# A decoder layer on one core: the two int8 roundings moved from VectorE to ScalarE

## The edit

ACT does the two roundings as `Identity(x * inv + bias)`, with the constant 1.5 * 2**23 in a new tile of one column. DVE keeps the three steps that make the scale and its inverse; its tile's overwriting now waits for ACT's reading. On ACT the rounding of the attention output stands ahead of the first four copies of keys, and the rounding of x1 at the end of the iteration.

```diff
+        plus_round = sb("plus_round", [P, 1])
...
+            def rounded(dst, src, inv, step, done, t):
+
+                act.wait_ge(step, t.n * 3 + 3)
+                activate(dst[:], src, ACT.Identity, bias=plus_round[:], scale=inv[:]).then_inc(done, 1)
...
                     activate(e_exp[:], ps_c[:, 0:EXPERTS], ACT.Exp, bias=neg_max[:], accum_out=e_sum[:])\
                         .then_inc(S["exp_route"], 1)
+                if live(i, 3):
+                    rounded(o_round, mix2[:].rearrange("p h d -> p (h d)"), o_inv, S["o_quant"], S["oint_ready"], c)
                 if live(i, 1):
                     keys_out(a_, 0, range(ROW_HEADS))
                     out_of(flat(attn_t), ps_a[:, 0:DIM], S["attn_t_mm"], S["attn_t_sb"], a_)
...
                 if live(i, 0):
                     out_of(v_sum[:, t.slot], ps_a[:, 0:HEAD_D], S["vsum_mm"], S["vsum_sb"], t)
+                if live(i, 1):
+                    rounded(x_round, x1[:], x_inv, S["x_quant"], S["xint_ready"], a_)
...
+            g.memset(plus_round[:], ROUND)
...
-            def quantised(src, mx, sc, inv, rnd, t, step, done):
+            def scales(src, mx, sc, inv, t, step):
...
                 v.reciprocal(inv[:], sc[:]).then_inc(step, 1)
-                yield
-                dve.wait_ge(step, at + 3)
-                v.tensor_scalar(rnd[:], src, inv[:], ROUND, ALU.mult, ALU.add).then_inc(done, 1)
                 yield
...
                 free(dve, S["x1bp_ready"], t.n)
+                free(dve, S["xint_ready"], t.n)
                 v.tensor_scalar(x1[:], resid[:], mv[:, 0:1], rstd[:], ALU.subtract, ALU.mult).then_inc(S["x1_ready"], 1)
                 yield
                 dve.wait_ge(S["x1_ready"], n)
-                yield from quantised(x1[:], xmax, x_scale, x_inv, x_round, t, S["x_quant"],
-                          S["xint_ready"])
+                yield from scales(x1[:], xmax, x_scale, x_inv, t, S["x_quant"])
...
+                free(dve, S["oint_ready"], t.n)
                 v.tensor_tensor(mix2[:], mix[:, :, 0:HEAD_D], c_inv[:].unsqueeze(2).broadcast_to([P, HEADS, HEAD_D]),
                                 ALU.mult).then_inc(S["mix2_ready"], 1)
                 yield
                 dve.wait_ge(S["mix2_ready"], n)
-                yield from quantised(mix2[:].rearrange("p h d -> p (h d)"), omax, o_scale, o_inv, o_round, t,
-                          S["o_quant"], S["oint_ready"])
+                yield from scales(mix2[:].rearrange("p h d -> p (h d)"), omax, o_scale, o_inv, t, S["o_quant"])
```

## The computation

```python
def _qdq(x):
    s = jnp.maximum(jnp.max(jnp.abs(x), axis=-1, keepdims=True) / 127.0, 1e-08)
    return jnp.clip(jnp.round(x / s), -127.0, 127.0) * s

q = _qdq(x) @ _qdq(wq).T + bq
kv = cond @ wkv.T + bkv
...
attn = _softmax(jnp.einsum('bnhd,bmhd->bhnm', q, k) * scale, axis=-1)
o = jnp.einsum('bhnm,bmhd->bnhd', attn, v).reshape(B, N, C)
out = _qdq(o) @ _qdq(wp).T + bp
```

## Where the time went without the edit

| | |
|---|---|
| time, median of 3 (lowest to highest) | 1370.64 us (1369.83 to 1371.89) |
| the profiled execution's own time | 1370.59 us |
| its span | 1368.8 us |
| busy over the span: PE, DVE, POOL, ACT | 1010.7, 923.5, 599.4, 446.9 us |
| between 400 and 650 us (250 us of attention): PE, DVE, ACT, POOL | 181.40, 207.75, 127.47, 108.67 us |
| granted TensorE clock in that stretch | 0.84 of full speed |
| DVE, both roundings, between 60 and 760 us | 11.0 us (31 of x) and 11.3 us (32 of the attention output) |

### Its profile

The page is one execution under the profiler, slowest core; times in us unless marked ns, Lnnn a source line. Parts: engine busy times, 40 slices in busy tenths (PEclk is TensorE's granted clock), DMA queues, the critical chain, the costliest instruction groups (busy, mean ns, idle before and its releaser), DMA issues.

```text
span 1368.8 us, 25810 instructions
## 1 busy us (share of the span) xinstructions
PE 1010.7 (74%) x6264; PEld 732.7 (54%) x6265; DVE 923.5 (67%) x2736; ACT 446.9 (33%) x1187; POOL 599.4 (44%) x853
## 2 busy tenths in 40 slices
PE   3687677677767776776578888689999999999000
PEld 2455455555555555554356556457777777776000
DVE  4678688887888788888562222246666666666798
ACT  1355355445544555455111111022222222222000
POOL 5534434453445344542156766623333333333222
PEclk9788788887888888888589999989999999999555
DMA  2155411111111111120023433333333333332885
GB/s 97 60 171 159 120 63 59 44 66 65 59 42 66 66 59 41 66 99 9 23 75 134 137 129 133 118 91 109 103 107 107 103 107 103 108 102 90 271 277 192
DMA packets 89981, 137.85 MB, mean 101 GB/s; under 512 B 12330, under 2 KB 71853, under 8 KB 89606
## 3 DMA queue, kind: packets, MB, share of 16 engines
q1 hardware_dynamic: 72286, 97.08, 23.1%
q0 software_dynamic: 13056, 36.19, 7.1%
q10 hardware_dynamic: 4608, 4.20, 0.9%
HBM read 69.20 MB, written 68.22 MB: 100 GB/s over the span
## 4 chain that ended last, share of the span: by engine, by line
PE 41%; DVE 23%; issue 18%; POOL 12%; DMA 3%; ACT 2%; POOLq 1%; DVEq 0%; SPq 0%; ACTq 0%
PE ps_a L686 9%; POOL sorted_rows L960 7%; PE ps_qkv L677 6%; PE ps_score L677 6%; DVE raw L1089 6%; PE ps_a L589 5%; PE ps_c L555 4%; DVE shifted L1102 3%; PE ps_kv L613 3%; PE ps_c L621 2%; DMA xt_in<-in_x_t 2%; PE ps_a L549 1%; PE ps_qkv L459 1%; DVE raw L1095 1%; POOL rstd L906 1%
## 5 line engine op out<-in xcount | busy, mean ns | idle before, releaser
L974 POOL DMA_INDIRECT result_rows<-prod,result_row x144 | 138.5, 962 | 235.7 <-DVE prod L1373 228.0
L917 POOL TENSOR_TENSOR prod<-qk 128x256 f32<-128x256 f32 (+3 forms) x128 | 192.3, 1536 | 21.6 <-ACT qk L712 19.1
L960 POOL DMA_INDIRECT sorted_rows<-k_blk,pos_in x128 | 124.1, 969 | 61.0 <-issue 32.1
L686 PE MATMUL ps_a<-w,c_prob_t 88*128 x576 | 148.2, 379 | 0.6 <-DVE c_prob_t L1348 0.6
L904 POOL TENSOR_TENSOR veps<-mv,eps 128x1 f32<-128x1 f32 x64 | 12.3, 192 | 306.0 <-DVE mv L1135 285.1
L712 ACT ACTIVATE k_blk<-ps_kv 128x256 f32<-128x256 f32 x176 | 67.6, 384 | 220.6 <-PE ps_kv L613 220.5
L686 PEld LDWEIGHTS ps_a<-w,c_prob_t 88*128 88x128 f32 x576 | 108.9, 189 | 39.3 <-issue 4.5
L1348 DVE COPY c_prob_t<-ps_c 88x256 f32<-88x256 f32 (+1 forms) x176 | 82.5, 469 | 51.4 <-PE ps_c L621 49.9
L549 PE MATMUL ps_a<-ident,attn 128*128 128x128 f32 x64 | 20.7, 423 | 125.4 <-DVE attn L1120 125.4
L1089 DVE TENSOR_REDUCE raw<-prod 128x16 f32<-128x256 f32 (+3 forms) x128 | 98.2, 809 | 14.6 <-POOL prod L917 11.2
L613 PE MATMUL ps_kv<-ident,k_blk 128*128 128x128 f32 x352 | 71.0, 283 | 49.7 <-DMA k_blk<-x_rows 26.7
(11 more groups left out here) (210 smaller groups left out, 2328.4 us busy)
## 6 DMA issues: line engine op xcount, KB each, us to landing
sorted_rows<-zeros SPq DMA_DIRECT2D x32, 594.0 KB, 3.1
k_blk<-sorted_rows SPq DMA_DIRECT2D x144, 132.0 KB
k_blk<-result_rows SPq DMA_DIRECT2D x32, 512.0 KB, 4.6
w<-in_w SPq DMA_DIRECT2D x3, 2816.0 KB
xt_in<-in_x_t SPq DMA_DIRECT2D x32, 128.0 KB, 2.4
ctx_in<-in_ctx_t SPq DMA_DIRECT2D x32, 128.0 KB, 2.4
x_in<-in_x SPq DMA_DIRECT2D x32, 128.0 KB, 2.1
x_rows<-x SPq DMA_DIRECT2D x32, 128.0 KB, 2.7
```

The source lines that it names most:

```text
L686: last = mm(ps_a[:, 0:DIM], hidden_t[:, (c - 1) % 2, j], w2[:, j, bass.ds(e_before * DIM, DIM)], start=(j == 0), stop=(j == 1))
L917: last = g.tensor_tensor(products(t, r), q[:, 4 * r:4 * r + 4].unsqueeze(2).broadcast_to(shape), k[:, 0:m].unsqueeze(1).broadcast_to(shape ...
L960: g.indirect_dma_start(out=sorted_dram, out_offset=bass.IndirectOffsetOnAxis(ap=pos_in[:, k, j:j + 1], axis=0), in_=row_in[:, k], in_offse ...
L974: g.indirect_dma_start(out=result_dram, out_offset=bass.IndirectOffsetOnAxis(ap=result_row[:, k:k + 1], axis=0), in_=down[:, k], in_offset ...
```

## Timing with the edit

| | before | after |
|---|---|---|
| time, median of 4 | 1370.61 us | 1383.57 us (1383.01 to 1384.81) |
| span of the profiled execution | 1368.8 us | 1381.2 us |
| first to last maximum of the cross-attention's scores on VectorE (32 tiles) | 55.9 to 655.2 us | 55.7 to 667.6 us |

The account below looks back on a forecast made before the run. A loop through DVE, ACT and PE sets the pace, some 19 us a tile. Attn_t's 0.5 us less 0.26 gives +0.24 where DVE sets the next start, 0.5 where PE does; mean 0.3 over 31 tiles, 9 us: 1380 us, range 1369 to 1388.

Parts of the forecast that it names:

- The copy of attn_t comes later: On ACT, the attention output's rounding ahead of the four key copies makes attn_t start 0.4 to 0.6 us later.
- VectorE's gain ahead of the residual is lost: At the residual, where DVE waits for PE's projection anyway, DVE's time saved ahead of it brings nothing.
- The rounding of x1 gains 0.26 us a tile: Behind the residual, x_round leaves DVE, gaining 0.26 us a tile as long as DVE runs without waiting.
- A later TensorE takes a part of that back: At the query product, where PE sets the next iteration's start, DVE waits more and nothing comes off the 0.5 us.
- The forecast's mean of 0.3 us a tile: Loss over 31 tiles, 9 us: +0.24 us a tile where DVE sets the next start, 0.5 where PE does.
- The other outcome that the forecast named: attn_t keeps its time on ACT; DVE's loop loses 0.26 and some 0.15 us: about 1358 us; chance of faster 0.15.

## Afterwards

### Why the prediction was right, and where a term was off

**The cause.** The forecast was 1380 us, 9 us slower than before; the kernel took 1383.57 us. The main cause of the loss is the place of the attention output's rounding on ScalarE: it stands ahead of four key copies that do not need it and waits there for an inverse scale from VectorE. With this rounding behind the key copies and nothing else moved, the kernel took 1360.83 us, 22.7 us less and 0.65% less than the kernel before. With this rounding alone on ScalarE, ahead of the keys, it took 1386.01 us (1.17% slower); with the rounding of x1 alone, 1361.44 us (0.65% faster).

The place acts in two ways, as the trace shows. The copy of the transposed attention (attn_t), for which TensorE's next projection waits, comes 0.37 us later in each tile. And the matmuls behind it run more often at the lower granted clock: from 160 to 640 us the clock was 0.84 before and is 0.82 after, and a matmul of the second projection takes 610 ns on average where it took 571 (634 ns in stretches at 0.50 of full speed, 380 ns at full speed). With the rounding behind the keys both were back (0.84 and 546 ns). The first way, less what the rounding of x1 gains, is 0.37 + 0.02 - 0.27 = 0.12 us a tile, an estimated 4 us over 31 tiles; most of the other 9 us goes with the lower clock (0.13 us a tile ahead of x1 and some 0.15 us at the query product). No run changed the clock by itself, so this split was read from the traces and not tried, and why the clock falls with this order stays open.

**The copy of attn_t comes later: right, and 0.5 us was too much.** The forecast put 0.4 to 0.6 us on it, with the keys' start some 1.1 us later, and 0.55 us of idle time before attn_t to swallow part of that. Measured from the start of the exponential of the self-attention to that of attn_t, the mean went from 2.72 to 3.09 us, so 0.37 us. The keys start 1.72 us after the exponential where it was 0.71, which is 1.01 us later; attn_t starts 1.37 us after the keys where it was 2.02, so 0.65 us of that is swallowed, and 0.36 to 0.37 us is left. The forecast had counted the whole lengths, 0.60 us for the rounding and 1.50 us for the four key copies. In the trace each starts before the one ahead of it has ended: after the change the keys follow 414.24 - 413.73 = 0.51 us behind the rounding's start, and attn_t 1.37 us behind theirs. On the length: the Trainium skill, on its page "ScalarE: Activation LUTs" (section "What ACT_TABLE_LOAD costs"), gives 186 ns and 0.833 ns an element for an activation with a fixed scale and bias, 93 ns more for each operand of one value a row, and an overlap of 93 ns; by it 256 elements with a scale and a bias would take an estimated 585 ns and free the engine after some 490. The trace agrees: 600 and 589 ns as means of the two roundings, and 0.51 us from start to start.

**VectorE's gain ahead of the residual is lost: right.** The tile attn, which TensorE transposes for attn_t, is made 0.16 us sooner after the exponential (1.56 to 1.40 us), and yet VectorE's wait for TensorE at the first residual grew from 31.6 to 47.4 us in all.

**The rounding of x1 gains 0.26 us a tile: right.** From x1 to the router's last instruction the mean fell from 3.07 to 2.80 us. Alone this half brought 8.4 us, which is 0.27 us for each of 31 tiles.

**A later TensorE takes a part of that back: right in its sign, and larger for a reason that the forecast did not have.** The forecast had TensorE later because attn_t is later, and VectorE waiting more for the query product. VectorE did wait for it in 15 tiles for 4 before, and from the router's last instruction to the query tile the mean grew by 0.19 us (2.30 to 2.49). With the rounding of x1 alone on ScalarE, or both with the keys first, it grew by 0.04 and 0.02 us only. What differs is TensorE's speed. From the start of attn_t to that of the query projection it took a mean of 10.63 us before and 11.12 us after, and 10.63 and 10.67 us in those two other kernels. All of the 0.49 us lies in the second projection and the input projection behind it, whose matmuls take 634 and some 1060 ns in stretches at the lower clock and 380 and 593 ns at full speed. From the first residual to x1 another 0.13 us were lost (3.72 to 3.85), as VectorE's wait for the second projection grew from 33.5 to 38.2 us. That projection does not start later, 2.51 and 2.52 us after attn_t; its matmuls ran more often at the lower clock. The forecast's sum had no term for the clock.

**The size was in part luck.** The forecast's mean of 0.3 us a tile had 0.5 us for attn_t where 0.37 was measured, and nothing for the lower clock. The two errors go against each other and left 0.40 us a tile. The halves do not add up either: alone they are worth -8.4 and +16.2 us, together some 13 us instead of 7.8. Beside the first rounding, the second gains 1386.01 - 1383.57 = 2.4 us instead of 8.4, though the two intervals there overlap. It then meets a clock of 0.82 where the first rounding alone has 0.83, and no run says why.

**The other outcome that the forecast named did not come in this order, and does in another.** It was that attn_t would keep its time because the keys filled ScalarE's gap, and it was given about 1358 us. With the keys ahead of the rounding this is what happens, and the kernel took 1360.83 us. The forecast's price for it was somewhat too high: beside the 0.27 us behind x1, its 0.15 us for VectorE ahead of attn brought next to nothing, as the rounding of x1 alone gave 1361.44 us. From the exponential to the residual the mean with the keys first is 1.40 + 1.19 + 2.92 = 5.51 us, against 5.54 before the change: TensorE then waits for the rounded tile before it projects attn_t (11.9 us in all).

### What to carry to other kernels

Work moved to an idle engine is paid for at its place in that engine's order: its wait counts as well as its length, and both fall on whatever stands behind it. Compare wait and length with the idle time ahead of the next instruction on the loop that sets the pace, and put work that is already ready in front, so that it fills the wait. Then look at the granted clock of the matmuls behind that loop, too: here the later copy came with more matmuls at the lower clock behind it. A move of two parts is worth timing in halves: here one half was worth -8.4 us and the other +16.2.

### What the runs showed of the hardware besides

One subtraction on VectorE, with both inputs in SBUF, takes 0.41 us or over four times that, in all the kernels. Rows from VectorE's timeline after the change, one row apart in the loop and then from the last tile:

```profile
429.64 0.41 DVE L1181 TENSOR_TENSOR mix<-ps_qkv,c_inv 128x256 f32<-128x256 f32 x1
429.98 1.78 DVE L1110 TENSOR_TENSOR shifted<-raw,row_max 128x256 f32<-128x256 f32 x1
...
647.02 0.41 DVE L1110 TENSOR_TENSOR shifted<-raw,row_max 128x256 f32<-128x256 f32 x1
```

and from GpSimd's:

```profile
425.49 5.99 POOL L928 TENSOR_TENSOR prod<-qk 128x256 f32<-128x256 f32 x4
...
642.89 0.19 POOL L953 CAST chosen<-top_idx 128x4 f32<-128x4 uint32 x1
656.57 0.19 POOL L915 TENSOR_TENSOR veps<-mv,eps 128x1 f32<-128x1 f32 x1 [13.50 <-DVE mv L1143]
```

The long one starts at 429.98 us inside GpSimd's products of the self-attention, which end at 425.49 + 5.99 = 431.48 us, and ends 0.28 us after them; the product with an input from PSUM, just before, keeps its 0.41 us. At 647.02 us GpSimd is idle, and the subtraction is short. The Trainium skill, on its page "SBUF — State Buffer" (section "Who interferes with whom"), states that a VectorE instruction with two SBUF inputs contends with a GpSimd instruction that reads SBUF, and that the ports they share are an exclusive lock. These rows agree, with 1.78 us against 0.41. No run took the products away, so this was read from the traces and not tried; it stands in the loop of the kernel before as well and is no part of the difference explained above.
